# Attention with transposed weighted values, score thirds issued ahead, two-part maxima, and centre taps on ScalarE

**Trace summary.** The page is one execution under the profiler, slowest core; times in us unless marked ns, Lnnn a source line. Parts: engine busy times, 40 slices in busy tenths (PEclk is TensorE's granted clock), DMA queues, the critical chain, the costliest instruction groups (busy, mean ns, idle before and its releaser), DMA issues. The chain is left out here.

```text
span 1032.5 us, 19657 instructions
## 1 busy us (share of the span) xinstructions
PE 886.7 (86%) x6482; PEld 791.0 (77%) x6482; DVE 598.4 (58%) x1824; ACT 424.0 (41%) x667; POOL 318.0 (31%) x375
## 2 busy tenths in 40 slices
PE   2988868995499999996999998489899969999997
PEld 1766657884388888995999997278888858888887
DVE  5999974536467666643556554257667633444443
ACT  0355542003134444334555554133444335545653
POOL 3111118602022334114333432222333142343332
PEclk9999988997599999997999999569999988999999
DMA  3730000000633333300000000334433200000000
GB/s 78 163 50 0 0 1 1 0 0 1 132 70 75 69 69 69 69 1 1 1 0 0 0 0 1 81 76 92 98 69 80 58 1 1 10 14 8 8 8 16
DMA packets 27560, 37.87 MB, mean 37 GB/s; under 512 B 9288, under 2 KB 24352, under 8 KB 27424
## 3 DMA queue, kind: packets, MB, share of 16 engines
q1 hardware_dynamic: 27520, 37.36, 17.1%
HBM read 25.06 MB, written 12.29 MB: 36 GB/s over the span
## 5 line engine op out<-in xcount | busy, mean ns | idle before, releaser
L1429 PE MATMUL ps<-w,ff_b_h 128*128 128x96 f32 x1536 | 181.8, 275 | 6.7 <-ACT ff_b_fT L1485 6.7
L1429 PEld LDWEIGHTS ps<-w,ff_b_h 128*128 128x128 f32 x1536 | 178.5, 192 | 10.5 <-issue 7.3
L1496 ACT ACTIVATE ff_b_h<-ps,b 128x512 f32<-128x512 f32 x192 | 128.7, 687 | 121.6 <-PE ps L1421 121.4
L1032 PE MATMUL ps<-values,at_b_pT 128*128 128x102 f32 x1344 | 162.0, 277 | 1.2 <-POOL at_b_pT L957 0.9
L1032 PEld LDWEIGHTS ps<-values,at_b_pT 128*128 128x128 f32 x1344 | 155.6, 193 | 3.6 <-issue 1.6
L1569 DVE SCALAR_TENSOR_TENSOR tok<-ps,ff_b_gate,tok 128x96 f32 (+1 forms) x224 | 56.0, 311 | 136.0 <-PE ps L1429 136.0
L957 POOL TENSOR_SCALAR_AFFINE_SELECT at_b_pT<-at_b_pT 128x768 f32<-128x768 f32 x64 | 54.6, 865 | 240.9 <-ACT at_b_pT L1142 240.3
L1205 DVE TENSOR_REDUCE at_b_mf<-ps 128x6 f32<-128x1536 f32 (+1 forms) x64 | 98.1, 1552 | 26.5 <-PE ps L1009 25.9
L1142 ACT ACTIVATE at_b_pT<-ps 128x1536 f32<-128x1536 f32 x64 | 80.9, 1291 | 43.3 <-PE ps L1017 43.1
L611 DVE SCALAR_TENSOR_TENSOR ca_qk<-ps,dw,ca_qk 96x225 f32<-96x225 f32 (+1 forms) x256 | 98.7, 447 | 0.0
L1007 PE MATMUL ps<-keys,at_b_qs 96*128 96x256 bf16 (+1 forms) x384 | 71.3, 274 | 23.8 <-issue 21.0
(11 more groups left out here) (227 smaller groups left out, 1486.5 us busy)
## 6 DMA issues: line engine op xcount, KB each, us to landing
at_parts<-at_b_part SPq DMA_DIRECT2D x96, 96.0 KB
at_b_qs<-at_parts SPq DMA_DIRECT2D x16, 288.0 KB, 4.2
keys<-at_parts SPq DMA_DIRECT2D x16, 288.0 KB, 5.2
at_b_qs<-at_parts SPq DMA_DIRECT2D x16, 192.0 KB, 5.7
keys<-at_parts SPq DMA_DIRECT2D x16, 192.0 KB, 6.3
w<-in_L_ffn_w SPq DMA_DIRECT2D x4, 576.0 KB
chan<-in_x SPq DMA_DIRECT2D x4, 384.0 KB, 5.4
at_b_qs<-at_parts SPq DMA_DIRECT2D x16, 96.0 KB, 6.4
```

Of the source, the lines that this page charges most:

```text
L1032: ins = nc.tensor.matmul(ps[:, 6 + u, OW * t:OW * (t + 1)], pT[:, u, k, h, P * t:P * (t + 1)], vp[:, slot, u, k, h, :], start=(n == 0), st ...
L1429: ins = nc.tensor.matmul(ps[:, 6 + e % 2, C * t:C * (t + 1)], h[:, e % 2, j, P * t:P * (t + 1)], f.w2[:, e * HC + j, :], start=(j == 0), s ...
L1496: nc.scalar.activation(h[:, e % 2, j, :], ps[:, 3 * (e % 2) + j, :], ACT.Gelu, bias=f.b1[:, e * HC + j:e * HC + j + 1]).then_inc(s_h, 1)
```

**Starting point.**

| | us |
|---|---|
| median of 3 runs | 1038.35 (1035.98 to 1043.4) |
| the profiled execution, its own time | 1034.51 |
| its span, first to last instruction | 1032.5 |
| channel attention, about | 28 to 155 |
| attention of layer 2, about | 247 to 471 |
| attention of layer 3, about | 644 to 845 |

**Task.**

```python
# channel attention: 3x3 depthwise taps on q, k, v
qkv = jnp.einsum('bchw,oc->bohw', x, w_qkv)
qkv = lax.conv_general_dilated(qkv, w_dw, (1, 1), 'SAME', feature_group_count=3 * c, ...)
...
# layer 2 (token attention): 16 images of 256 tokens, 6 heads of 16, own token masked
attn = jnp.einsum('bhnd,bhmd->bhnm', q, k) / C ** 0.5 / temperature
attn = jax.nn.softmax(jnp.where(diag, -jnp.inf, attn), axis=-1)
out  = jnp.einsum('bhnm,bhmd->bhnd', attn, v)
t    = t + out.transpose(0, 2, 1, 3).reshape(B, N, C) @ proj_w.T + proj_b
...
# layer 3: the same with a causal mask and a scale of 16 ** -0.5
```

**Patch.** In the attention of both layers:

- `weighted_values` swaps its operands: the values of a head (32 columns: 16 values, the one, and zeros) are loaded into the array, and the weights stream, up to 256 columns. The result is transposed, with heads 0 to 3 in four bands of 32 PSUM partitions and heads 4 and 5 of both query halves in four more. ScalarE copies it to SBUF (`keep_weighted`), and TensorE turns it back (`turn_weighted`, three transposes an image).
- The scores of an image come in three parts of two PSUM banks instead of two of three, with three maxima (1024, 1024 and 1024 columns; in the causal layer 1024, 512 and 768), and so do the transposed scores and the exponentials.
- The maxima are split into two bf16 parts instead of three (12 rows in the stacks, two small VectorE instructions instead of four).
- ScalarE takes over from VectorE the copy of the turned tokens (`normed`), that of the values (`values`) and the second copy of turned maxima (`rows`). Queries and keys, and their parts, are made for both images in one instruction instead of two.
- The order is new on every engine (`body`), with one more pair in flight; the reads of the stacks wait for the transposed scores two pairs back (`s_ST`).

In the channel attention ScalarE makes the centre taps (`centre_tap`), one image ahead, placed behind the copy of the turned keys; VectorE keeps the eight others. The diff, cut to its core (the `body` shown is ScalarE's in the attention):

```diff
-                def weighted_values(i, slot, u, t):
-                    if t == 0:
-                        pe.wait_ge(s_zero, 4 * i + 2 * u + 2)
...
-                        ins = nc.tensor.matmul(ps[:, 6 + u, OW * t:OW * (t + 1)], pT[:, u, k, h, P * t:P * (t + 1)],
-                                               vp[:, slot, u, k, h, :], start=(n == 0), stop=(n == len(terms) - 1))
...
+                def weighted_values(i, slot, u):
+
+                    for k in range(TPI):
+                        pe.wait_ge(s_zero, 4 * i + 2 * u + k + 1)
+                        n0 = P if causal and k else 0
+                        for h in range(4):
+                            nc.tensor.matmul(ps[32 * h:32 * (h + 1), 6 + u, n0:N], vp[:, slot, u, k, h, :], pT[:, u, k, h, n0:N],
+                                             start=(k == 0), stop=(k == TPI - 1), skip_group_check=True)
+                    for k in range(TPI):
+                        for t in range(k if causal else 0, TPI):
+                            for h in (4, 5):
+                                g = 2 * t + h - 4
+                                ins = nc.tensor.matmul(ps[32 * g:32 * (g + 1), 6 + u, N:N + P], vp[:, slot, u, k, h, :],
+                                                       pT[:, u, k, h, P * t:P * (t + 1)], start=(k == 0),
+                                                       stop=(k == (t if causal else TPI - 1)))
...
+                def body(i, slot, back, ahead, nxt):
+                    if back == 2:
+                        out(i - 2, 1)
+                    if back:
+                        weights(i - 1, 1, 0)
+                        keep_weighted(i - 1, 0)
+                        weights(i - 1, 1, 1)
+                    if ahead:
+                        normed(i + 2, slot)
+                    if back:
+                        weights(i - 1, 1, 2)
+                    rows(i, slot, 0)
+                    if ahead:
+                        high(i + 2)
+                    if back:
+                        out(i - 1, 0)
+                        keep_weighted(i - 1, 1)
+                    weights(i, 0, 0)
+                    if ahead:
+                        middle(i + 2)
+                    weights(i, 0, 1)
+                    weights(i, 0, 2)
+                    if nxt:
+                        values(i + 1, 1 - slot)
+                    rows(i, slot, 1)
...
+                def centre_tap(b, slot):
+                    act.wait_ge(s_qk, b + 1)
+                    for t in range(2):
+                        nc.scalar.activation(qkc[:, slot, t, :], ps[0:C, slot, N * t:N * (t + 1)], ACT.Copy,
+                                             scale=m.dw0[:, t, 4:5]).then_inc(s_centre, 1)
```

More of the change, by code:

```diff
@@ L29 @@
 H, D = 6, 16
-VD = D + 1
-MAX_ROWS = 3 * H
-OW = H * VD
+VW = 2 * D
+MAX_ROWS = 2 * H
 Q = 4 * P
@@ L1138, in weights, with normed @@
-                def weights(i, u, tiles=range(TPI)):
-                    for t in tiles:
-                        n0 = P if causal and t == 1 else 0
-                        act.wait_ge(s_ST, 4 * i + 2 * u + t + 1)
-                        nc.scalar.activation(pT[:, u, t, :, n0:N], heads(3 * t)[:, :, n0:N], ACT.Exp).then_inc(s_ex, 1)
-                def rows(i, slot):
-                    act.wait_ge(s_M, 2 * i + 1)
-                    nc.scalar.copy(qs[C:KR, slot, :, 0, :], max_rows()).then_inc(s_mr0, 1)
+                def normed(i, slot):
+                    act.wait_ge(s_T, i + 2)
+                    nc.scalar.copy(xT[:, slot, :, :].rearrange("c u n -> c (u n)"), ps[0:C, 7, :]).then_inc(s_xT, 1)
@@ L1158, in step @@
                     if ahead:
-                        rows(i + 1, 1 - slot)
-                        weights(i + 1, 0, (0,))
-                    out(i, 1)
+                        normed(i + 2, slot)
+                    if back:
+                        weights(i - 1, 1, 2)
+                    rows(i, slot, 0)
                     if ahead:
-                        weights(i + 1, 0, (1,))
-                parts(first, waits=first > 0)
-                parts(first + 1)
-                rows(first, 0)
@@ L1168, in _ @@
-                weights(first, 0)
-                with act.Fori(first // 2, end // 2 - 1) as j:
-                    for slot in range(2):
-                        step(2 * j + slot, slot, 2)
-                step(end - 2, 0, 1)
-                step(end - 1, 1, 0)
+                        high(i + 2)
+                    if back:
+                        out(i - 1, 0)
+                        keep_weighted(i - 1, 1)
+                    weights(i, 0, 0)
+                    if ahead:
+                        middle(i + 2)
@@ new lines, in body @@
+                    weights(i, 0, 1)
+                    weights(i, 0, 2)
+                    if nxt:
+                        values(i + 1, 1 - slot)
+                    rows(i, slot, 1)
+                normed(first, 0)
+                high(first, False)
+                normed(first + 1, 1)
+                middle(first)
+                values(first, 0)
+                high(first + 1)
+                middle(first + 1)
+                bodies(act, body)
+                last = end - 1
@@ L1279, in _ @@
[L1279 to L1287 removed]
+                        out(i - 1, 1)
+                    if ahead:
+                        lows(i + 2)
```

468 lines of the change are left out of this document (257 added, 211 removed).

**Outcome.** The kernel now needs 7.6% less time.

The changed kernel takes 959.64 us (median of 4 runs, 958.24 to 963.36), the kernel before, beside it, 1039.09 (4 runs, 1035.98 to 1043.4): a ratio of 0.9238, 95% interval 0.9194 to 0.9283. The forecast was 975 with a range of 935 to 1010. The profiled execution has a span of 959.2 us, against 1032.5 before.

The account below looks back on a forecast made before the run. The prediction took VectorE to bound the channel attention (119.19 of 127 us) and TensorE both attention layers. Gains of 25 + 22 + 12 = 59 us off the profiled 1034.5 gave 975, range 935 to 1010.

Parts of the forecast that it names:

- centre taps: Channel attention: moving these taps from VectorE to ScalarE cuts the period from 7.48 to 6.7 us, gaining 12 us.
- the attention's term: Both attention layers: gains of 25 us in layer 2 and 22 us in layer 3.
- Weights by values: Attention matmuls in four bands, partly overlapped: 2.8 us an image in layer 2, 2.25 in layer 3.
- lower bound: Weights by values: records start no closer than 0.058 us, so at least 1.86 us an image, 1.62 in layer 3.
- bands overlap to the issue limit: Rival for weights by values: 1.86 and 1.62 us an image instead of 2.8 and 2.25; 950 us; chance 18%.
- The chain of a pair: Attention loop's order across engines sets the period: 19.8 us against 23.6 in layer 2, 17.4 against 20.9 in layer 3.
- The layers' sums: Start, pairs and tail added up: layer 2 199 us against 224, layer 3 179 against 201.
- The other engines: Busy time a pair of layer 2: VectorE about 14 us, ScalarE 13.7, TensorE 18.5.
- Stacks at nothing: Attention's stack reads on SP's queue land 2.6 us before wanted, costing nothing; below a period of about 17 they would show.
- Bands in a row: Rival for weights by values: no overlap, 5.18 and 4.05 us an image; 1042 us, no change within 1%; chance 12%.
- in a row with loads exposed: Rival for weights by values: no overlap and each record also pays its load, 104 us on top; 1146 us; chance 8%.
- ScalarE's order, the lesser case: ScalarE's order holds both attention layers about 2 us a pair longer than the chain; 1007 us; chance 5%.

Follow-up runs that it names:

- head_order: Changed kernel with weights by values of heads 0 to 3 sent head by head, both key halves back to back, instead of key half by key half; 964.11 us.
- two_bands: Changed kernel with heads' weighted values alternating between two bands of 32 partitions instead of four, no sum over key halves; 991.18 us.
- rows_vector: Changed kernel with the second image's maxima rows copied by VectorE instead of ScalarE, ahead of the last remainder of the keys; 968.71 us.
- after_again: The changed kernel itself, run again unaltered beside some of the experiments; 959.28 us.
- bound_first: Changed kernel with VectorE's bound of the squares put ahead of the maximum in the channel attention; 950.57 us.
- no_mask: bound_first without the 24 mask matmuls a pair that follow the scores on TensorE; 949.75 us.
- one_band: Changed kernel with all weighted values sent to partitions 0 to 31 of their bank, no sum over key halves; 1058.42 us.

**Why the prediction was right, and where its steps were off.**

The forecast of 975 lies 15 us above the result, inside its own range. But its sum of 59 us held two errors of opposite sign: the attention gave 74.5 us for a forecast 47, and the stretch with the centre taps gave none for a forecast 12. That the total came within 15 us is in part luck: with the attention's term alone in error, it would have been 27 off.

- **Weights by values: the term was mis-sized.** 2.8 us an image was forecast, 1.44 measured; 2.25 and 1.27 in layer 3 (by the forecast's own rule, 4 matmuls of 256 columns and 10 of 128 are 2.16, and 3.89 in a row instead of 4.05). The step that failed is "if the second must wait for the first, it holds up the next band". It does not: head_order shows a band's record starting ahead of records sent before it into a busy band. The Trainium skill ("TensorE: Matmul & The Clock Gate", Part 3) has matmuls start and end strictly in the order sent, and 2.38 times the speed for three bands; here four bands gave 5.32 / 1.44 = 3.7 times, and the order of starts does not hold over bands.
- **Its lower bound was broken too.** 1.86 came from starts 0.058 apart, records that each use all 128 columns. Records into different bands start 7 ns apart; the row did not bound the case. Nor were these the closest starts of the trace: at 88.01 and 88.06 L415 and L361 start 0.05 us apart. The rival "bands overlap to the issue limit", 950, was right in direction, and in mechanism short of what happened.
- **The chain of a pair: right.** two_bands, with an image at 2.73 us, nearly has the forecast's 2.8 and tests the rest of the sum: periods of 19.50 and 17.42 against 19.8 and 17.4. That each microsecond counts twice came out as 2.0 in three of four steps. With 1.44 instead of 2.8 the chain gives 19.8 - 2.7 = 17.1 in layer 2 (measured 16.9) and 17.4 - 2.0 = 15.4 in layer 3 (measured 16.2). In layer 3's loop TensorE waits in every pair some 0.6 us for ScalarE's rows (L1242), 0.5 for VectorE's maxima (L1314) and 0.4 for the token copy (L1214); in layer 2 the first two come to 0.2 us each in four pairs. The chain let VectorE's maxima "fit within", and rows_vector shows that VectorE's order can set the period. Which wait holds the missing 0.8 us is not settled.
- **The layers' sums: right in layer 2, off in layer 3.** two_bands takes layer 2 from 216.1 to 190.0 and layer 3 from 192.9 to 177.0: 26.1 and 15.9, against 25 and 22. In layer 3 the changed kernel's clock stays at the 1.2 GHz level for 51.2 us (599.2 to 650.4), before for 41.0 (645.8 to 686.8); the first pairs pay for it. The forecast had the clock back for the second pair. In after_again the stretch was 41.0, so its length is not fixed: there the fourth token copy follows the third after 17.77 us instead of 20.25, and layer 3 takes 163.0 us instead of 164.3. two_bands, too, had 51.2 us; so the clock accounts for 1 to 2.5 of the 6 us that are missing there, and the rest is open.
- **The other engines: right.** VectorE about 14 forecast, 13.18 measured; ScalarE 13.7 and 13.13; TensorE 18.5, less 2.7 for the shorter weighted values, 15.8 and 16.01.
- **Stacks at nothing: right in the loops, with less to spare than at the forecast's period.** In the profiled execution of the change no wait of TensorE for them stands in the loops of periods 16.9 and 16.2; at the end of each layer, where the pairs have less work, there is one of 0.70 us (layer 2) and one of 1.70 (layer 3). The forecast said that they "would show" below a period of about 17. They begin to near 16: bound_first, with the same attention, has waits of 0.38 and 0.44 us in two of four pairs of layer 3, and no_mask, at 15.5, has 0.2 to 0.8 us in three of four.
- **Centre taps: wrong.** 12 us forecast from VectorE "without a gap" at 6.7. The taps did come early enough, and ScalarE's squares did not hold up anything; the step that failed is taking VectorE's busy time for its period without asking what each of its waits is released by. The maximum waits 0.47 us for TensorE's scores [0.47 <-PE ps L415, above], and through the bound behind it this closes a loop of 7.28. Between the stage's first and last maximum 2.7 us were gained (108.0 instead of 110.7); a start 0.6 us later and a longer convolution (below) took them back. The 6.7 was reached to the hundredth by bound_first, with one exchange of order, and the two runs of that order differ by 10.8 us, near the forecast's 12.
- **The rivals.** Bands in a row (1042 forecast) and in a row with loads exposed (1146) were tried by one_band: 1058, with an image at 5.32 for the forecast's 5.18 in a row, and 4.03 for 4.05 (3.89 by its own rule; 0.11 us of each is the change to the whole array). The 1042 held the 12 us of the centre taps, which did not come. The loads stay covered even with a single band. ScalarE's order, the lesser case, did not come: its waits for TensorE before `keep_weighted` are there (1.1 us at most), as the forecast's chain has them.

One loss was not in the forecast: the convolution is some 2 us longer. The channel attention's last instruction comes 1.1 us earlier than before, and the first copy of layer 2 comes 1.0 us later; the convolution's matmuls take 344 ns on average (L722) instead of 337. In this execution, and likewise in after_again, the granted clock is 0.50, the 1.2 GHz level, in two more stretches of 3.4 us; in this one from 169.2 and from 234.0 us:

```profile
169.20:172.60 3.40, 3.40 (x12) 3.25 (x11) 0.00 (x0) 0.00 (x0) 3.10 (x3) 0.50 0.02 5
234.00:237.40 3.40, 3.40 (x19) 3.25 (x17) 1.31 (x2) 2.05 (x2) 0.00 (x0) 0.50 0.02 5
```

Ahead of them TensorE was busy for 2.01 of 4.00 us (165 to 169) and for 3.01 of 6.00 (228 to 234). The kernel before has no such stretch there (1.00 from 170.7 to 228.5), and one_band, whose convolution is the changed kernel's, has none either: its matmuls take 337 ns, and the stretch from the channel attention's end to the first copy takes 94.2 us as before (94.1), not 96.2. So the loss goes with the clock, not with the instructions of the stage.

**What to carry to other kernels.**

When a matmul's output has few partitions, put such matmuls in disjoint bands of 32 and count the longest band, not the sum; then ask how often that stretch stands on the loop, since here each microsecond counted twice. Before an engine is relieved, find for each of its waits what releases it: work taken off the busiest engine pays only until the first wait that had been hidden, and one exchange of order can be worth more than the offload. Time taken off ahead of a consumer that is late anyway (scores ahead of the maxima in layer 2) mostly becomes waiting.

**What the runs showed of the hardware that was not expected.**

Four fp32 matmuls into four bands of 32 partitions run fully side by side, as two records each: groups of four records 7 ns apart, a group each 0.216 us for 256 columns and 0.109 for 128. A band takes its next record when it is free, even if others were sent before (head_order). A change between bands and the whole array costs about 0.1 us. At the start of layer 2, where TensorE is busy for 11 of 28 us, the granted clock is at the 1.2 GHz level for 37.5 us in the kernel before (from 243.0), 44.4 in the changed one (from 244.3) and 58.0 in no_mask, where it took back 3.4 us; at the start of layer 3 the length differs between two executions of the changed kernel (51.2 and 41.0).
